# An audio tower on one core: single-pass products in three places, a weight prologue in one DVE pass, twelve products of ones at the start, and one written-out order of the stages per engine

**Profile.** The page is one execution under the profiler, slowest core; times in us unless marked ns, Lnnn a source line. Parts: engine busy times, 40 slices in busy tenths (PEclk is TensorE's granted clock), DMA queues, the critical chain, the costliest instruction groups (busy, mean ns, idle before and its releaser), DMA issues.

```text
span 777.4 us, 13476 instructions
## 1 busy us (share of the span) xinstructions
PE 702.1 (90%) x4017; PEld 412.5 (53%) x4017; DVE 579.6 (75%) x1134; ACT 479.5 (62%) x778; POOL 214.2 (28%) x167
## 2 busy tenths in 40 slices
PE   2685889999999999999999999999999999988866
PEld 1554455655655555655555555555555556454432
DVE  3234558889697887879797887878797887898644
ACT  2053547676667576667667666767667676776544
POOL 3113233324242331214242332313242322403100
PEclk9786989999999999999999999999999999999978
DMA  5000003325160705234160706143160706051633
GB/s 112 21 14 27 0 26 92 124 70 184 35 217 25 225 1 170 81 108 143 41 210 25 226 0 195 56 119 132 46 205 25 226 6 228 5 205 47 214 127 112
DMA packets 59520, 80.17 MB, mean 103 GB/s; under 512 B 5172, under 2 KB 59368, under 8 KB 59496
## 3 DMA queue, kind: packets, MB, share of 16 engines
q1 hardware_dynamic: 59496, 79.88, 32.0%
HBM read 67.80 MB, written 4.33 MB: 93 GB/s over the span
## 4 chain that ended last, share of the span: by engine, by line
PE 76%; issue 8%; DVE 7%; ACT 5%; POOL 3%; DMA 1%; ACTq 0%; SPq 0%; DVEq 0%; POOLq 0%
PE bank L1050 13%; PE bank L939 13%; PE bank L1042 12%; PE bank L974 6%; PE bank L988 6%; PE bank L982 6%; PE bank L951 5%; PE bank L1001 3%; ACT gl L548 2%; PE bank L1017 2%; POOL lnr L435 2%; PE bank L1031 2%; PE bank L960 2%; PE bank L1006 1%; DVE al L715 1%
## 5 line engine op out<-in xcount | busy, mean ns | idle before, releaser
L548 ACT ACTIVATE gl<-bank,vcol 128x472 f32<-128x472 f32 x256 | 154.9, 651 | 107.0 <-PE bank L1042 87.6
L824 DVE TENSOR_TENSOR gl<-gl,cwb 128x472 f32<-128x472 f32 x256 | 167.9, 684 | 18.6 <-DMA cwb<-cw_rows 12.6
L435 POOL TENSOR_TENSOR lnr<-lnve,nhalf 118x8 f32<-118x8 f32 x48 | 87.2, 1825 | 294.0 <-DVE lnve L699 244.4
L1050 PE MATMUL bank<-gl,w2s 128*64 128x472 f32 x512 | 126.2, 576 | 0.0
L445 POOL TENSOR_TENSOR u<-xc,u 128x472 f32<-128x472 f32 x64 | 74.3, 1189 | 185.7 <-ACT u L515 185.7
L1042 PE MATMUL bank<-ah,w1h 64*128 64x472 f32 x256 | 63.4, 491 | 21.9 <-ACT gl L548 18.9
L1042 PEld LDWEIGHTS bank<-ah,w1h 64*128 64x128 f32 x256 | 24.4, 187 | 84.4 <-ACT gl L548 63.8
L1050 PEld LDWEIGHTS bank<-gl,w2s 128*64 128x64 f32 x512 | 33.8, 136 | 58.6 <-issue 47.3
L515 ACT ACTIVATE u<-bank,bias_g 128x472 f32<-128x472 f32 x64 | 38.2, 651 | 34.4 <-PE bank L974 34.4
L744 DVE TENSOR_TENSOR dt<-bank,dt 128x472 f32<-128x472 f32 x64 | 40.0, 646 | 24.0 <-PE bank L994 21.9
L982 PE MATMUL bank<-xc,xpw 128*64 128x472 f32 x256 | 56.1, 560 | 0.9 <-ACT u L515 0.7
(11 more groups left out here) (137 smaller groups left out, 1312.5 us busy)
## 6 DMA issues: line engine op xcount, KB each, us to landing
cwb<-cw_rows SPq DMA_DIRECT2D x128, 472.0 KB, 7.7
xs<-in_x_dram SPq DMA_DIRECT2D x16, 250.0 KB
cfd<-cf SPq DMA_DIRECT2D x16, 236.0 KB, 2.2
h2d<-h SPq DMA_DIRECT2D x16, 236.0 KB, 2.3
out_dram<-acc SPq DMA_DIRECT2D x16, 234.0 KB
w1f<-in_L_ffn_W_dram SPq DMA_DIRECT2D x2, 256.0 KB
cw_rows<-cwT SPq DMA_DIRECT2D x16, 29.5 KB, 1.6
wr_s<-in_L_tok_w_real_dram SPq DMA_DIRECT2D x1, 256.0 KB, 4.2
```

The costliest lines, as they stand in the source:

```text
L435: pool.tensor_tensor(lnr[:, i, :], lnve[:, i, :], nhalf[:, :], ALU.pow).then_inc(ln_r[i], 1)
L548: act.activation(gl[e % NGL][:, half(h)], HID[h][:, 0:W], ACT.Gelu, bias=b1c[:, e:e + 1]).then_inc(gelu_done, 1)
L824: dve.tensor_tensor(gl[e % NGL][:, half(h)], gl[e % NGL][:, half(h)], cwb[:, e, h, :], ALU.mult)\
L1050: mm = pe.matmul(YB[rows(p), 0:W], w2s[:, e, :], gl[e % NGL][:, half(p)], start=False, stop=(e == E - 1))
```

**Starting point.**

| what | value |
| --- | --- |
| time, median of 3 runs | 780.44 us (779.22 to 780.69) |
| the profiled execution: time, span | 779.23 us, 777.4 us |
| mean granted TensorE clock | 0.968 |
| PE busy | 702.1 us (90%), 4017 instructions |
| DVE busy | 579.6 us (75%), 1134 instructions |
| ACT busy | 479.5 us (62%), 778 instructions |
| POOL busy | 214.2 us (28%), 167 instructions |
| PE's share of the chain of waits | 76% |
| HBM traffic over the span | 93 GB/s |

**Computes.**

```python
w_eff = cos(phases) * w_real - sin(phases) * w_imag            # (64, 64, 16)
h = conv1d(x, w_eff)                        # x (64, 250, 64) -> (64, 235, 64)
h = h + attn(layernorm(h))                  # two layers, each with sequence length 1:
#   xr = layernorm(z) @ in_w + in_b ; xs, gate = split(xr)      # 64 -> 2 x 128
#   xc = silu(xs * conv_w[last tap] + conv_b)
#   dt, Bm, Cm = split(xc @ xproj_w) ; dt = softplus(dt @ dt_w + dt_b)
#   y = dt * xc * sum_s(Bm * Cm) + D * xc                       # state starts at 0
#   z = (y * silu(gate)) @ out_w + out_b + z
f = layernorm(h)
p = softmax(f @ gate_w + gate_b) ; cw = p kept at its top 2 of 8 experts
h = h + sum_e cw[:, e] * (gelu(f @ W1[e] + b1[e]) @ W2[e] + b2[e])
```

**Patch.** The written orders of all five engines replace `step`: every stage call of every chunk is listed by hand for chunks 0 to 1 and 8 to 15, and a loop covers chunks 2 to 7. In the products, `spread_states` takes two F32R products (high and low part of `bcp`, made by ACT's `states_hi` and POOL's `states_lo`) for one float32 product; `gate` takes two products of 32 columns per group for three of 16, and DVE adds the two halves; `expert_bias` takes one F32R product over 48 rows for one float32 product over 16 rows. The taps are made on 128 partitions in two DVE multiplies, and PE's `fold` product adds the real and the imaginary half. PE multiplies ones by ones twelve times ahead of the taps. The rest of the layer and expert weights is split into separate functions placed in the order. Cut to its core:

```diff
+        wri = sb("wri", [2 * COUT, CIN * K])
+        fold = sb("fold", [2 * COUT, COUT])
+        gwc = sb("gwc", [128, 2, 2, E], F32R)
+        b2r = sb("b2r", [3 * EP, 2 * D], F32R)
+        bch = [sb(f"bch{i}", [2 * DS, W], F32R) for i in range(2)]
+        bcl = [sb(f"bcl{i}", [2 * DS, W], F32R) for i in range(2)]
+        onesr = sb("onesr", [128, DI], F32R)
...
 # GpSimd
-            pool.wait_ge(conv_in, ALL_CONV)
-            pool.wait_ge(sin_ready, 1)
-            pool.tensor_tensor(wk2[:, :, :], wi_s[:, :].rearrange("o (i k) -> o k i", k=K), angle(1), ALU.mult)\
-                .then_inc(wk2_ready, 1)
+            def states_lo(l, c):
+                pool.wait_ge(bch_ready[l], c + 1)
+                reuse(pool, spread_done[l], 2 * c)
+                pool.tensor_tensor(bcl[l][:, :], bcp[l][:, :], bch[l][:, :].bitcast(F32), ALU.subtract)\
+                    .then_inc(bcl_ready[l], 1)
...
 # ScalarE
+            def weight_halves(c):
+                act.wait_ge(cwT_done, c + 1)
+                reuse(act, b2_done, c)
+                act.copy(cwH[:, :], HID[1][0:3 * EP, 0:W]).then_inc(cwH_ready, 1)
+            def states_hi(l, c):
+                act.wait_ge(bcp_ready[l], c + 1)
+                reuse(act, spread_done[l], 2 * c)
+                act.copy(bch[l][:, :], bcp[l][:, :]).then_inc(bch_ready[l], 1)
...
 # VectorE
-            link(dve.tensor_tensor(wk[:, 1:K + 1, :], wr_s[:, :].rearrange("o (i k) -> o k i", k=K), angle(0), ALU.mult))
-            dve.wait_ge(wk2_ready, 1)
-            dve.tensor_tensor(wk[:, 1:K + 1, :], wk[:, 1:K + 1, :], wk2[:, :, :], ALU.subtract).then_inc(wk_ready, 1)
+            def tap_weights(h):
+                k = slice(h * K // 2, (h + 1) * K // 2)
+                dve.wait_ge(conv_in, ALL_CONV)
+                dve.wait_ge(sin_ready, 1)
+                dve.tensor_tensor(wk[:, 1 + k.start:1 + k.stop, :], wri[:, :].rearrange("o (i k) -> o k i", k=K)[:, k, :],
+                                  cs[:, k].rearrange("o (k a) -> o k a", a=1).broadcast_to([2 * COUT, K // 2, CIN]),
+                                  ALU.mult).then_inc(wk_ready, 1)
...
+                dve.tensor_tensor(cwq[:, :, 4, :], weight, picked, ALU.mult).then_inc(cw_part, 1)
+                dve.tensor_tensor(cwq[:, :, 0, :].bitcast(F32R), weight, picked, ALU.mult).then_inc(cw_part, 1)
+                dve.tensor_tensor(cwq[:, :, 2, :].bitcast(F32R), weight, picked, ALU.mult).then_inc(cw_part, 1)
+                dve.wait_ge(cw_part, 3 * c + 3)
+                dve.tensor_tensor(cwq[:, :, 1, :].bitcast(F32R), cwq[:, :, 4, :], cwq[:, :, 0, :], ALU.subtract)\
+                    .then_inc(cw_ready, 1)
...
 # TensorE
-            pe.wait_ge(wk_ready, 1)
-            for b, taps, _ in tap_banks():
+            for n in range(12):
+                pe.matmul(bank[7][:, 0:DI], ones[:, :], ones[:, :], start=True, stop=True)
+            def tap_blocks(b):
...
+                        mm = pe.matmul(bank[1 + b][:, (j % 4) * 128 + p * COUT:(j % 4) * 128 + (p + 1) * COUT],
+                                       wk[:, 2 * j + 1 - p:2 * j + 3 - p, :].rearrange("o k i -> o (k i)"),
+                                       fold[:, :], start=True, stop=True)
...
             def spread_states(l, h, c):
-                pe.wait_ge(bcp_ready[l], c + 1)
+                pe.wait_ge(bcl_ready[l], c + 1)
                 pe.wait_ge(dt_ready[l], 2 * c + h + 1)
-                pe.matmul(RING[l][h][:, 0:W], ones[rows(h), :], bcp[l][rows(h), :], start=True, stop=True)\
+                pe.matmul(RING[l][h][:, 0:W], onesr[rows(h), :], bch[l][rows(h), :], start=True, stop=False)
+                pe.matmul(RING[l][h][:, 0:W], onesr[rows(h), :], bcl[l][rows(h), :], start=False, stop=True)\
                     .then_inc(spread_done[l], 1)
...
-                    for n, (v, w) in enumerate(((ah, gwh), (ah, gwl), (al, gwh))):
+                    for n, (v, w) in enumerate(((ah, gwc), (al, gwz))):
...
             def expert_bias(c):
-                pe.wait_ge(cwT_ready, c + 1)
+                pe.wait_ge(cwH_ready, c + 1)
                 reuse(pe, acc_ready, c)
-                pe.matmul(YB[:, 0:W], b2z[:, :, :].rearrange("k p d -> k (p d)"), cwT[:, :], start=True, stop=False)\
-                    .then_inc(b2_done, 1)
+                pe.matmul(YB[:, 0:W], b2r[:, :], cwH[:, :], start=True, stop=False).then_inc(b2_done, 1)
...
-            run_steps(pe, step, 4)
+            with pe.Fori(2, 8) as i:
+                expert_bias(i)
+                conv(1, i + 3)
+                spread_states(0, 0, i + 2)
+                hidden(0, i)
+                spread_states(0, 1, i + 2)
+                spread_states(1, 0, i + 1)
+                conv(2, i + 3)
+                hidden(1, i)
...
+            project_in(1, 0, 15)
+            gate(14)
...
+            expert_weights(14)
+            hidden(0, 14)
...
+            turn(2, 15)
+            gate(15)
+            expert_out(4, 14)
+            expert_weights(15)
+            expert_out(5, 14)
+            hidden(0, 15)
...
```

More of the change, by code:

```diff
@@ L257, in reuse @@
                 eng.wait_ge(last, n)
-        def on(c, stage, *which):
-            if c is not None:
-                stage(*which, c)
         def first(c):
             return isinstance(c, int) and c == 0
[L268 to L274, removed]
+        tap_banks = []
+        for b in range((JT + 3) // 4):
+            j0, j1 = 4 * b, min(4 * b + 4, JT)
+            tap_banks.append((slice(j0, j1),
+                              bank[1 + b][:, 0:(j1 - j0) * 128].rearrange("p (j m) -> p j m", m=128)))
         def rows(p):
@@ new lines, in _ @@
+            load_taps()
+            load(0)
+            load(1)
+            load_layers()
+            load_experts()
+            keep_c(0)
+            load(2)
+            load(3)
+            keep_c(1)
+            keep_c(2)
+            load(4)
+            cw_out(0)
+            keep_h2(0)
+            cw_in(0, 0)
+            cw_in(1, 0)
+            cw_in(2, 0)
+            cw_in(3, 0)
+            cw_in(4, 0)
+            cw_in(5, 0)
+            cw_in(6, 0)
+            cw_in(7, 0)
@@ new lines, in _ @@
+            cw_out(1)
+            keep_c(3)
+            cw_in(0, 1)
+            cw_in(1, 1)
+            keep_h2(1)
+            cw_in(2, 1)
+            cw_in(3, 1)
+            cw_in(4, 1)
+            cw_in(5, 1)
+            cw_in(6, 1)
+            cw_in(7, 1)
+            load(5)
+            store(0)
+            store(1)
+            cw_out(2)
+            keep_c(4)
+            cw_in(0, 2)
+            keep_h2(2)
+            cw_in(1, 2)
+            load(6)
+            with sp.Fori(2, 8) as i:
+                cw_in(2, i)
+                cw_in(3, i)
+                cw_in(4, i)
+                cw_in(5, i)
+                cw_in(6, i)
+                cw_in(7, i)
+                keep_c(i + 3)
+                cw_out(i + 1)
+                keep_h2(i + 1)
+                cw_in(0, i + 1)
+                cw_in(1, i + 1)
+                load(i + 5)
+                store(i)
@@ new lines, in _ @@
+            by_gate(1, 0, 1)
+            ln_variance(0, 3)
+            product(1, 1, 0)
+            by_gate(1, 1, 1)
+            product(2, 0, 0)
+            ln_scale(0, 3)
+            product(2, 1, 0)
+            ln_variance(1, 2)
+            second_out(1)
+            product(3, 0, 0)
+            outer_scale(3)
+            product(3, 1, 0)
+            ln_scale(1, 2)
+            ln_variance(2, 1)
+            product(4, 0, 0)
+            product(4, 1, 0)
+            turned_lo(0, 3)
@@ new lines, in _ @@
+            product(5, 0, 0)
+            ln_scale(2, 1)
+            product(5, 1, 0)
+            turned_lo(1, 2)
+            turned_lo(2, 1)
+            product(6, 0, 0)
+            product(6, 1, 0)
+            product(7, 0, 0)
+            gate_shift(1)
+            product(7, 1, 0)
+            gate_pick(1)
+            head_lo(4)
+            bc_product(0, 3)
+            bc_product(1, 2)
+            clamp(1, 0, 2)
+            clamp(0, 0, 3)
+            gate_weigh(1)
+            time_step(1, 0, 2)
@@ new lines, in _ @@
+            product(1, 0, 1)
+            product(1, 1, 1)
+            product(2, 0, 1)
+            ln_variance(0, 4)
+            ln_variance(1, 3)
+            second_out(2)
+            outer_scale(4)
+            product(2, 1, 1)
+            product(3, 0, 1)
+            ln_scale(0, 4)
+            ln_variance(2, 2)
+            product(3, 1, 1)
+            ln_scale(1, 3)
+            product(4, 0, 1)
+            product(4, 1, 1)
+            ln_scale(2, 2)
+            product(5, 0, 1)
@@ new lines, in _ @@
+            product(1, 0, 8)
+            by_gate(1, 0, 9)
+            by_gate(1, 1, 9)
+            product(1, 1, 8)
+            ln_variance(0, 11)
+            product(2, 0, 8)
+            product(2, 1, 8)
+            ln_variance(1, 10)
+            second_out(9)
+            product(3, 0, 8)
```

(348 more changed lines are left out.)

1844 lines of the change are left out of this document (1575 added, 269 removed).

**After the run.** Run time stayed within half a per cent, up by 0.46%.

The changed kernel takes 783.42 us (median, 777.42 to 791.91), the kernel before 779.03 us in the same series (777.38 to 780.69). The ratio is 1.0046, with a 95% interval of 1.0029 to 1.0063: slower by 0.3 to 0.6%, where 731 us had been forecast. The longest of the 20 runs of the change, over 1.5% above the fastest, is left out of the ratio, and the median of the other 19 is 782.63 us. The profiled execution of the change took 784.84 us over a span of 783.0 us.

The account below looks back on a forecast made before the run. The prediction took PE to bound the kernel in the middle of the run (busy 39.70 of 40 us) and summed 780.4 - 22 - 6 - 2 - 12 - 7 = 731 us, with a range of 714 to 752 us.

Parts of the forecast that it names:

- the start: Ahead of the first conv: POOL's 3.93 us multiply goes, one DVE pass does both halves, angle steps get shorter; 6 us less.
- the fill: First chunks, PE idle for lack of independent work: an order written per chunk takes weights off the chain; 12 us less.
- the drain: Last chunks, PE idle for lack of independent work: an order written for each chunk mixes them; 7 us less.
- the products of ones: Before the first conv's 27 products (8.53 us): twelve products of ones may raise the clock earlier; 2 us less.
- Fewer passes: Spread, gate and bias products on PE: about 1.5 us less per chunk, 24 us over 16 chunks, taken as 22.
- The clause on slack: Per chunk, ACT's three added copies and DVE's few short operations should fit their slack; part of the 22 us term.
- The rival named in the prediction: Written order misfits real durations, splits delay spread products: every chunk waits 4 us more, about 790 us; slower: chance 0.04.

**Why the prediction was wrong.**

**The main cause.** The change wins time at the start and in the middle, and the orders written by hand outside the loop lose it again. With only chunks 8 to 15 put into the order of the kernel's own loop, the kernel took 765.5 us instead of 783.4. So the written tail costs 17.9 us, more than the whole difference to the kernel before (779.0 us). With only the stages ahead of the loop put into that order it took 779.0 us, so the written fill costs 4.4 us. The two were not run together. The forecast had counted both written orders as gains, 12 us in the fill and 7 in the drain. The sum can also be closed without them: with the products as before and everything else changed, the kernel took 789.9 us, 10.4 us more than the kernel before, where the start, the products of ones, the fill and the drain together had been forecast at 27 us less.

**Fewer passes: 22 us forecast, 6.5 us measured.** The argument was that PE has no slack in the middle, so that what leaves PE comes off the time, 1.5 us per chunk, for all 16 chunks, and that the slack of ACT and DVE holds the new copies and short operations. As PE work the size was about right: counting each product up to the start of the next, spread went from 29.8 to 23.9 us, gate from 20.2 to 16.2 and bias from 16.8 to 5.0, in all 21.7 us. It was also right for the loop: with the old products in the new order the interval is 43.0 us, with the new ones 41.4, so of the 2.1 us won per chunk against 43.5 the products bring 1.6 and the loop's new order 0.5. The step that failed is that this saving was counted for all 16 chunks, also for those outside the loop: with the old products the changed kernel took 789.9 us, so the new ones bring 6.5. They take 30.0 us from PE's busy time and add 25.7 us to its idle time, as in the written fill and tail PE waits for other engines. From the weight rows of chunk 7 to the last ACT copy the kernel takes 366.0 us with the new products and 366.6 with the old ones.

The clause on slack failed too, in the order of the kernel before: there the halves of the states cost 23.0 us, 767.0 us with the spread in float32 and 790.0 with the halves. POOL's subtractions run beside DVE's chain of small operations, which PE's next expert waits for. An operation of 118x64 that takes 0.22 us alone takes about 1.1 us beside POOL, and PE's waits for the copied weight rows grow from 3.9 to 17.4 us over the run. That these waits carry the loss is read from the traces; ACT's copies of the states and the clock were not tried apart.

**The start and the products of ones: 6 and 2 us forecast.** The first conv ends at 19.1 us instead of 27.1, so the two together won the 8 us of the forecast, but the split between them was wrong and the agreement of the sum is luck. Without the ones the first conv starts at 17.1 us, only 1.4 us earlier than in the kernel before, and ends at 24.42, 2.65 us earlier. So the new way to make the taps brings 2.65 us and not 6, and the ones bring 5.35 us and not 2. The forecast counted the 3.93 us of POOL that go and not that PE then has 36 products for the taps instead of 18, in 7.58 us without the ones and 3.97 us with them, against 2.15 us. It also took the slow first conv from a row that shows a clock of 0.77 for 20 to 40 us; in the trace that is a stretch at the lower level from 30.6 us on, after the conv has ended. What was slow is the conv's first part, nine products in 3.91 us against 2.14 for the last nine: PE had begun to work at 14.0 us, and the first record of the clock at its full level starts at 23.8. At the end of the run the ones are worth 1.8 us between the medians (785.2 against 783.4), within the spread of the runs. What takes the rest is not shown.

**The fill: 12 us forecast.** The lead over the kernel before is 8.0 us at the end of the first conv, 10.0 at the weight rows of the first chunk and 3.8 at those of chunk 2, so the written order loses 4.2 us on this way. With the fill in the loop's order the lead at chunk 2 is 12.6 us. The step that failed is that an order written for each chunk is better than a regular one with stages left out. The same step fails in the tail, at a higher price.

**The drain: 7 us forecast, and lost instead.** From the weight rows of chunk 7 to the last ACT copy the changed kernel takes 366.0 us and the kernel before 346.6, although it needed 2.1 us less per chunk up to there. The order puts the copy of chunk 8's weight rows behind four clamps and two time-step operations, which delays it by 4.7 us against the loop's order, and has its values made beside a burst of POOL, in 4.6 us instead of 1.3; it comes 48.9 us after that of chunk 7 instead of 41.4. Between chunks 13 and 14 the step is 49.1 us, and what makes it was not followed. With the loop's order up to the end, the stretch from chunk 12 on still takes 15.0 us more than in the kernel before (144.3 against 129.3), so that order is no good drain either.

**The clock.** The changed kernel is at the lower level (1.2 GHz) for 75.1 us of the span, the kernel before for 50.4, and PE work done there is 60.0 against 32.6 us. At half speed the difference of 27.4 us is worth up to 13.7, an estimate. With the 5.5 us of the products of ones it is part of why PE's busy time grew by 4.6 us instead of falling. But the kernel with the loop's order in its tail is at the lower level for 78.5 us and is still 17.9 us faster, so the clock does not decide between these two. No term of the sum stood for it in the fill and the drain, where PE stands idle most.

**The rival named in the prediction**, that the written order does not fit the real durations, was right in its first half and wrong in the place: it had every chunk 4 us longer, while the loop is 2.1 us shorter per chunk and the loss sits in the stretches around it. Its second half, that the splits put waits ahead of the spread products, did not happen in the changed kernel: PE waits for POOL's halves for 0.4 us in the whole run.

**What to carry to other kernels.**

Judge a hand-written order by the time between the same step of consecutive chunks, stretch by stretch: here the loop ran at 41.4 us and the written tail had steps of 48.9 and 49.1, and unrolling the loop's own order was worth 17.9 us. Work taken from an engine comes off the time only in the stretches where that engine is full: here 30.0 us less of PE's busy time was 6.5 us less of the whole. Work moved from a full engine to ones with slack is free only if it stays off the chains that the full engine waits for; look at which small operations on those chains it will run beside. Products, order and prologue that come in one change should be timed apart: the gate and bias products, the prologue and the products of ones in the old order gave 767.0 us, better than the whole.

**What the runs showed of the hardware.**

- DVE beside POOL. In the changed kernel, DVE operations of 118x64 with two SBUF operands take 0.22 us (`cwq`, 50 that overlap no POOL operation) or 0.95 us on average (14 that do), up to 1.22, and the clamp of 128x472 takes 0.40 us (38) or 1.06 us (26). The Trainium skill, "GPSIMD Engine Reference", section 1, lists the SBUF interfaces of GpSimd as shared with VectorE, with contention for DVE instructions in a 2-port perf mode or with two SBUF inputs. The trace agrees for the small operations, which have two SBUF inputs, and the slowest of them last about as long as the POOL operation beside them, 1.18 us. The clamp has one input, and no run here shows its mode. In the old order, taking away POOL's subtractions of the states and ACT's copies for them brought two of the small operations, `lpw` and the first `cwq`, from 0.96 and 1.01 us on average to 0.22.
- The clock from a cold start. The granted clock reads 1.00 in the first 13 us, yet the 36 products of the taps are 0.11 us apart behind the products of ones and 0.21 apart without them. The trace's first record of the clock, at the full level (2.4 GHz), starts at 8.7 us with the ones, at 19.9 without them and at 23.8 in the kernel before; ahead of that record the rows read 1.00, though the taps without the ones run at about half speed there. The Trainium skill, "TensorE: Matmul & The Clock Gate", section "What's actually happening", says that the default state is throttled and that activity releases it; the traces agree.
- Straight code was not slower than the loop: the same order took 41.4 us per chunk in the loop and 40.8 written out.
